# SyncE's branch over the general program: ahead of the stores or behind them

### What does this kernel compute?

```python
h = jnp.maximum(_layernorm(x), 0.0)
# L0: h and weight quantised to 4 bits
support = relu(matmul(xq, wq) * act_delta * wgt_delta)       # 4096 x 512
x = x + matmul(adj / scale, quantised(support)) * scale * support_delta
h = jnp.maximum(_layernorm(x), 0.0)
# L1: attention over relation pairs, on h
x = x + aggregator_factor @ h
```

### Which lines change?

Three parts. SyncE waits for the flag and branches directly behind its loads; the four stores and the wait for them stand in a block of their own, `finish_sync`, behind the general block, and end with a jump to the end block. TensorE makes the flag's product ahead of its last 16 sums, not behind them. VectorE writes the flag ahead of `row_sum(2)`, not ahead of `row_aggregate(3)`.

```diff
         @block.sync
         def _(sp):
+            load, store = sync_fast(sp)
+            load()
             hint = sp.mark_branch_hint_location()
-            sync_fast(sp)
-            enough = fast_is_enough(sp)
-            sp.wait_ge(shared["stored"], 16 * G)
-            sp.br_cond(enough, end, "general_sync").branch_hint(hint)
+            sp.br_cond(fast_is_enough(sp), "finish_sync", "general_sync").branch_hint(hint)
             with nc.body("general_sync", valid_engines=[sp.engine]):
                 sync_general(sp)
+                sp.br(end)
+            with nc.body("finish_sync", valid_engines=[sp.engine]):
+                store(0)
+                store(1)
+                store(2)
+                store(3)
+                sp.wait_ge(shared["stored"], 16 * G)
                 sp.br(end)
...
         products(10)
         products(11)
+        flag_sum()
         sums(8, 2, lo)
...
         sums(8, 3, hi)
-        flag_sum()
...
         row_shift(0)
         row_shift(1)
+        need_of_general()
         row_sum(2)
         row_statistics(2)
         row_sum(3)
         row_aggregate(2)
         row_statistics(3)
-        need_of_general()
         row_aggregate(3)
```

More of the change, by code:

```diff
@@ L289, in store, with load @@
             sp.dma_start(out[g * P:(g + 1) * P, :], res[:, g, :]).then_inc(stored, 16)
[L291 to L303, removed]
+        def load():
+            load_weight(0)
+            load_weight(1)
+            load_x(0)
+            load_x(1)
+            load_scan(0)
+            load_scan(1)
+            load_scan(2)
+            load_scan(3)
+            sp.dma_start(adj_in[:, :, :], own_adj[:, :, :]).then_inc(adj_landed, 16)
+        return load, store
     def keep_awake(pe, n):
```

### Where does the old version spend its time?

The page is one execution under the profiler, slowest core; times in us unless marked ns, Lnnn a source line. Parts: engine busy times, 40 slices in busy tenths (PEclk is TensorE's granted clock), DMA queues, the critical chain, the costliest instruction groups (busy, mean ns, idle before and its releaser), DMA issues. The chain is left out here.

```text
span 70.2 us, 1052 instructions; the slowest of 8 cores (66.0 to 70.2 us)
## 1 busy us (share of the span) xinstructions
PE 45.4 (65%) x289; PEld 26.2 (37%) x289; DVE 44.8 (64%) x126; ACT 38.6 (55%) x88; POOL 27.5 (39%) x51
## 2 busy tenths in 40 slices
PE   0300082997906399999899999999999999000000
PEld 0200050855804397355674444534554443000000
DVE  2600016667968949307969994999999997994000
ACT  1601589037799960199822538996999577110000
POOL 5987400017195806681007995406260006700000
PEclk9999999999999855569999999999999999955555
DMA  0679999999999950399701775720000000334400
GB/s 0 119 152 292 348 278 259 284 338 308 324 282 292 389 215 19 67 256 284 292 4 14 221 182 154 251 84 0 0 0 0 0 0 0 149 149 159 158 6 0
DMA packets 2522, 11.10 MB, mean 158 GB/s; under 512 B 338, under 2 KB 338, under 8 KB 2130
## 3 DMA queue, kind: packets, MB, share of 16 engines
q1 hardware_dynamic: 1872, 7.87, 35.9%
q0 software_dynamic: 640, 3.15, 15.5%
q10 hardware_dynamic: 2, 0.00, 0.0%
HBM read 9.96 MB, written 1.05 MB: 157 GB/s over the span
## 5 line engine op out<-in xcount | busy, mean ns | idle before, releaser
L307 PE MATMUL psum<-ones,ident 128*128 128x256 f16 x61 | 10.8, 335 | 6.3 <-DMA w_sb<-weight 6.3
L328 PE MATMUL psum<-wq,xqT 128*128 128x512 f16 x48 | 13.2, 420 | 0.0
L915 POOL DMA_INDIRECT late_in<-nodes,index x8 | 8.1, 1009 | 9.2 <-DVE index L727 7.5
L504 ACT ACTIVATE sr<-psum,sc 128x512 uint16<-128x512 f32 x12 | 8.1, 685 | 5.5 <-PE psum L328 5.5
L347 PE MATMUL psum<-support,lo 128*128 128x512 f16 x32 | 10.4, 380 | 0.1
L347 PE MATMUL psum<-support,hi 128*128 128x512 f16 x32 | 10.2, 379 | 0.0
L307 PEld LDWEIGHTS psum<-ones,ident 128*128 128x128 f16 x61 | 6.8, 121 | 8.5 <-DMA w_sb<-weight 6.3
L629 DVE BATCH_NORM_STATS2 x_bn<-x_in 128x6 f32<-128x512 f32 x4 | 2.6, 681 | 8.5 <-DMA x_in<-own_x 8.5
L905 POOL TENSOR_SCALAR zq<-x_in,x_lin 128x512 uint8<-128x512 f32 x4 | 3.7, 941 | 9.7 <-DVE x_lin L640 9.6
L496 ACT ACTIVATE xqT<-psum,byte_top 128x1024 f16<-128x1024 f16 x6 | 6.6, 1108 | 1.2 <-PE psum L317 1.1
L328 PEld LDWEIGHTS psum<-wq,xqT 128*128 128x128 f16 x48 | 4.9, 106 | 6.0 <-issue 1.7
(11 more groups left out here) (98 smaller groups left out, 75.8 us busy)
## 6 DMA issues: line engine op xcount, KB each, us to landing
scan<-adj_scan SPq DMA_DIRECT2D x2, 1024.0 KB, 15.1
scan<-adj_scan SPq DMA_DIRECT2D x2, 768.0 KB, 16.7
w_sb<-weight SPq DMA_DIRECT2D x2, 512.0 KB, 6.8
x_in<-own_x SPq DMA_DIRECT2D x2, 512.0 KB, 9.6
adj_in<-own_adj SPq DMA_DIRECT2D x1, 1024.0 KB, 20.9
out<-res SPq DMA_DIRECT2D x4, 256.0 KB, 2.4
late_in<-nodes,index POOLq DMA_INDIRECT x8, 4.9
par_row<-scalars ACTq DMA_DIRECT2D x1, 0.0 KB
```

What stands on the lines that cost most here:

```text
L307: pe.matmul(keep_ps, ident[:, :], ones[:, :].bitcast(F16), start=True, stop=True)
L328: mm = pe.matmul(psum[:, I_BANK + i % 2, :], xqT[:, p % 2, i % 2 * FT + c, :], wq[:, c, :], start=(c == 0), stop=(c == FT - 1))
L504: act.activation(sr[:, p % 2, i % 2, :], psum[:, I_BANK + i % 2, :], ACT.Relu, scale=sup_coef).then_inc(sr_ready, 1)
L915: pool.indirect_dma_start(late_in[:, k, :], None, nodes[k // FILLED][:, :], bass.IndirectOffsetOnAxis(ap=index[:, k:k + 1], axis=0)).then_ ...
```

### How fast was the old version?

| what | value |
| --- | --- |
| time, median of 3 runs | 72.34 us (71.97 to 73.15) |
| the profiled execution's own time | 71.97 us |
| its span, first to last instruction, slowest core | 70.2 us |
| spans of the eight cores | 66.0 to 70.2 us |
| PE, DVE, ACT, POOL busy in the span | 65%, 64%, 55%, 39% |

### What happened to the run time?

New time over old: 0.9696, so faster.

| | before | after |
| --- | --- | --- |
| median, 6 runs each | 71.97 us (71.62 to 73.15) | 69.66 us (69.23 to 70.48) |
| ratio, 95% interval | | 0.9696 (0.963 to 0.9763) |
| span, slowest core | 70.2 us (core 4) | 67.4 us (core 1) |
| spans of the eight cores | 66.0 to 70.2 us | 63.7 to 67.4 us |

By the ratio the kernel is 3.0% faster; the medians lie 2.3 us apart. Where the 2.3 us went is read from SyncE's own instructions. First the single instructions of four lines of the kernel after (duration in ns, then first and last start in us); they answer to the earlier trace rows.

A forecast was written before the change was run, and what follows sets the result against it. The end was taken as bound by TensorE's last sums, VectorE's rows, then SyncE alone. Saving 2.6 - 0.2 + 0.1 = 2.5 us, at most 0.2 given back, from 72.3 us gave 69.9 us, range 69.2 to 71.3.

The forecast's parts named there:

- The main step: SyncE, branch to drain at the end: 2.6 us of uncovered code fetch, which the early branch and flag would cover.
- The first two stores can go out late at no cost: SyncE's stores begin at 61.5 us, first two up to 1.7 us later; the last two, ready at 63.1 and 64.0, don't notice.
- 61.5 was forecast: SyncE's first store: flag at about 58.1 us, load and test 0.7, fetch 2.6, so stores can begin at 61.5.
- The jump behind the stores costs 0.1 to 0.3 us: SyncE, behind the stores: only an unconditional jump into the adjoining end block is left, put at 0.1 to 0.3 us.
- if it missed too, nothing would be gained: SyncE's jump into the end block also misses, costing its own 2.6 us; time stays 72.3; no separate chance given.
- VectorE gains 0.1 us by the flag's write: VectorE's last stretch loses the flag's 0.13 us, as the write moves into its idle 0.5 us ahead of 58.4.
- TensorE gives back at most 0.2: TensorE makes the flag's sum near 56 us, in its 0.4 us idle for the support tile; at most 0.2 us lost.
- the landing of the last store: SyncE's wait from last store's issue (64.0 us) to its branch (67.3); the sum gave it no change.
- The 2.5 us forecast: Whole kernel: 2.6 - 0.2 + 0.1 = 2.5 us saved, at most 0.2 of it given back on TensorE.

The follow-up runs named there:

- the run in which all engines branch at once: Changed kernel with the flag's product and write put back to their old late places, SyncE still branching early; 72.17 us, ratio 0.9947 to the kernel before.

### Why was the prediction right?

**The main step: 2.6 us between SyncE's branch and its drain are a fetch with nothing beside it, and the change covers it.** Right, and it is the cause of the gain. In the kernel before, SyncE met its branch behind all stores, at 67.3 us, and reached the end block at 70.0. In the kernel after it branches at 58.2, issues the first store at 60.8 and goes from its last jump to the drain in 0.2 us. Two runs show that the price lay in the way over the general program: with SyncE's general program taken out from between branch and end, and nothing else changed, branch to drain fell from 2.6 to 0.2 us and the kernel to a ratio of 0.9639 (0.9488 to 0.9789); with the stores' block laid down ahead of the general one in the changed kernel, the jump to the end crossed the general program and took 2.5 us again, and the ratio went back to 0.9875 (0.9811 to 0.9939). The edit also moved SyncE's prefetch hint, from 0.8 to 6.9 us; the 2.5 us stayed, and with the hint in its new place they stood ahead of the stores or behind them, as the blocks lay.

**The first two stores can go out late at no cost, as the last two set the end.** Right. The first left at 60.8 us (61.5 was forecast, from a core that ran 0.5 us later), the last at 63.5, right behind the last result at 63.45. It hangs on the flag's early place: with SyncE's part of the change alone the fetch ended 0.9 us after the last result on the core shown, the last store left 2.6 us after it, and the ratio was 0.9947 (0.9904 to 0.999).

**The jump behind the stores costs 0.1 to 0.3 us; if it missed too, nothing would be gained.** It took 0.2 us.

**VectorE gains 0.1 us by the flag's write, TensorE gives back at most 0.2.** The first term was mis-sized: VectorE's way from `row_sum(2)` to the last result took 5.57 us before and 5.56 after, so the gain was nil. The write had stood in a shadow: from the start of VectorE's last statistics to that of the aggregate behind them it was 0.73 us both with the write between them (60.58 to 61.31) and without it (60.05 to 60.78). The second was within its bound, but not by the way that was given for it. The flag's products were to run in TensorE's wait of 0.4 us for the support tile; they started 0.05 us behind the tile and pushed the sums back. From the start of TensorE's last product of x with the weight to that of VectorE's last `row_sum` it was 4.1 us before and 4.2 after, so 0.1 us was given back.

**What the sum left out: the landing of the last store.** The prediction held it constant. It was 3.3 us from issue to SyncE's branch on the slowest core before, 3.1 to 3.4 on all eight. With the flag's move alone it was 2.1 to 2.5, and the kernel took 71.61 us against 72.40 (ratio 0.9886, 0.9785 to 0.9987), where the prediction gave that part of the change 0.1 us at most. The reason is TensorE's own fetch of 16 KB behind its branch, which in the kernel before fell among the last two stores: with TensorE's general program left out of the kernel before the landing was 2.2 to 2.5 us and the ratio 0.9867 (0.9781 to 0.9953). In the changed kernel that fetch comes ahead of the first store, and on five cores the landing is 2.3 to 2.5 us; but the fetches behind ScalarE's and VectorE's branches fall among the last stores, and the other three show 3.4 to 3.5 us. With ScalarE's and VectorE's general programs left out of the changed kernel the landing was 2.0 to 2.2 us on all eight, and the time 68.59 us where before took 71.67 (no interval). Why three cores are held up and five not is open. So on the slowest cores the end reads: from the last result to the drain 70.0 - 63.98 = 6.0 us before and 67.2 - 63.45 = 3.75 after, 2.3 us less, of which 2.6 - 0.2 = 2.4 are the fetch and the last store's landing gives 0.2 back (3.5 against 3.3). The 2.5 us forecast came out 0.2 too large by that. That the landing came to nearly nothing in the sum is luck: the prediction knew neither of the two effects on it, and they cancel only on the three slow cores. The slowest of the other five reached its drain at 66.7 us, where the slowest core did at 67.2.

The Trainium skill, DMA: Bandwidth & Descriptors, section Queues, rings and completion order, says that each DMA engine takes turns between the queues that have work for it, a packet at a time. The traffic in the kernel before fits that: a tail of 16 to 33 GB/s behind the last store, gone with the 16 KB packet. That the two met on one and the same DMA engine is read from the rate of the tail, and was not seen directly.

### What carries over to other kernels?

On SyncE a branch or jump over the general program costs 2.5 to 2.8 us here, wherever it stands, and up to 3.6 in the run in which all engines branch at once; the other engines' branches cost 0.1 to 0.6. Look from the last store's completion to the drain, and if a gap stands there, take the branch while the engine would wait anyway, and lay the rest of its work down next to the end block. It takes both halves: the earlier branch and the earlier value that it tests. Other engines' fetches can hold up the stores that they fall among, so branches are better not taken while the last output leaves.

### What did the runs show of the hardware?

- In the kernel before every engine has a prefetch hint for its branch, at 0.7 to 0.9 us. TensorE's, ScalarE's, VectorE's and GpSimd's branches lead to the drain within 0.1 to 0.6 us, SyncE's took 2.6; with its hint moved to 6.9 us in the changed kernel it still took 2.5 to the first store. Why SyncE's hint doesn't help is open; no run left it out or moved it alone.
- One 16 KB packet of instructions among the last two stores of 256 KB each makes the last one land about 0.9 us later: to SyncE's next step it is 3.1 to 3.4 us on the eight cores with it, and 2.2 to 2.5 with TensorE's general program left out. An 8 KB packet does so on some cores and not on others.
- The branch instructions themselves are short: 59 to 73 ns conditional and 49 ns unconditional on SyncE, 393 ns for TensorE's (242 to 246 with its general program left out). The Trainium skill, Advanced Engine Details and Errata, section Control Flow Timing, has about 51 ns for the unconditional one, and SyncE's 49 agrees; for the conditional one it has about 108 ns, and here the measured 59 to 73 decide for SyncE.
